# Sparse experts: each block scatters its results to token order, and the combine reads rows in place of gathering

**Profiler page.** The page is one execution under the profiler, slowest core; times in us unless marked ns, Lnnn a source line. Parts: engine busy times, 40 slices in busy tenths (PEclk is TensorE's granted clock), DMA queues, the critical chain, the costliest instruction groups (busy, mean ns, idle before and its releaser), DMA issues. The chain is left out here.

```text
span 1827.4 us, 39615 instructions
## 1 busy us (share of the span) xinstructions
PE 1507.1 (82%) x11666; PEld 1165.8 (64%) x11666; DVE 1256.5 (69%) x4545; ACT 1046.2 (57%) x3220; POOL 776.4 (42%) x1204
## 2 busy tenths in 40 slices
PE   0599999999999999994861999960179999599998
PEld 0488888898888888883530577750056667355554
DVE  5599999999999999996741655544456555544544
ACT  4588888888888888883430455540056767122222
POOL 0766666666666666662176000017556563000000
PEclk9899999999999999997885999995579999599999
DMA  7664000000000000001152334433310100000000
GB/s 279 200 191 107 12 0 0 0 0 0 0 0 0 0 0 0 0 2 53 42 165 98 91 118 122 123 98 104 102 36 22 28 21 7 3 1 12 12 11 11
DMA packets 73446, 94.64 MB, mean 52 GB/s; under 512 B 22778, under 2 KB 61050, under 8 KB 71830
## 3 DMA queue, kind: packets, MB, share of 16 engines
q1 hardware_dynamic: 67222, 76.85, 13.6%
q0 software_dynamic: 6144, 16.79, 2.8%
HBM read 62.41 MB, written 39.85 MB: 56 GB/s over the span
## 5 line engine op out<-in xcount | busy, mean ns | idle before, releaser
L666 ACT ACTIVATE prob<-bS,ntop 128x128 f32<-128x128 f32 x512 | 181.5, 369 | 49.2 <-DVE ntop L477 49.2
L574 POOL TENSOR_TENSOR rs<-ve,half 128x6 f32<-128x6 f32 x128 | 177.6, 1388 | 0.0
L1380 POOL DMA_INDIRECT f_xn<-by_row,f_rows x64 | 60.8, 950 | 246.5 <-DMA by_row<-f_yst 227.3
L450 DVE TENSOR_SCALAR qn<-qn,mv,rs 128x128 f32<-128x128 f32 x512 | 146.1, 348 | 6.4 <-POOL rs L574 4.7
L321 PE MATMUL bS<-kT,qT 128*128 128x128 f32 x1024 | 138.4, 279 | 12.6 <-ACT prob L666 12.3
L582 POOL TENSOR_SCALAR kv<-kv,rs,nb 128x128 f32<-128x128 f32 x256 | 132.4, 522 | 27.5 <-POOL nb L577 27.5
L297 PE MATMUL bq<-w,xq 128*128 128x256 f16 x1024 | 134.4, 275 | 7.2 <-DVE xq L422 7.2
L637 ACT ACTIVATE qT<-bqT,vecs 128x256 f32<-128x256 f32 x256 | 134.9, 596 | 3.4 <-PE bqT L281 3.4
L321 PEld LDWEIGHTS bS<-kT,qT 128*128 128x128 f32 x1024 | 126.0, 194 | 16.4 <-issue 14.2
L338 PE MATMUL bO<-pT,kv 128*128 128x256 f32 x512 | 131.9, 380 | 1.9 <-ACT pT L650 1.9
L355 PE MATMUL bY<-wproj,catq 128*128 128x256 f16 x1024 | 132.7, 273 | 0.8 <-DVE catq L497 0.8
(11 more groups left out here) (287 smaller groups left out, 4208.3 us busy)
## 6 DMA issues: line engine op xcount, KB each, us to landing
by_slot<-zeros SPq DMA_DIRECT2D x1, 10112.0 KB, 32.8
f_xblk<-by_slot SPq DMA_DIRECT2D x79, 128.0 KB, 2.2
by_row<-f_yst SPq DMA_DIRECT2D x79, 128.0 KB, 1.7
f_wstage<-by_expert SPq DMA_DIRECT2D x16, 480.0 KB
l_piece<-in_f_w SPq DMA_DIRECT2D x16, 312.0 KB, 2.9
wo_stage<-in_wproj SPq DMA_DIRECT2D x8, 512.0 KB, 4.1
by_expert<-in_f_w SPq DMA_DIRECT2D x18, 128.0 KB, 2.9
x<-in_x SPq DMA_DIRECT2D x1, 2048.0 KB, 8.3
```

Of the source, the lines that this page charges most:

```text
L450: done = nc.vector.tensor_scalar(qn[:, off % 4, h, :], qn[:, off % 4, h, :], mv[:, t, h, 0:1], rs[:, t, h:h + 1], ALU.subtract, ALU.mult)
L574: nc.gpsimd.tensor_tensor(rs[:, t, :], ve[:], r["half"][:, 0:6], ALU.pow).then_inc(rs_ready, 1)
L666: done = nc.scalar.activation(prob[:, t, h, :], bS[:, h, :], ACT.Exp, bias=ntop[:, t, h:h + 1], scale=SCALE, accum_out=total[:, t, h:h + 1])
```

**Starting point.**

- three runs: 1805.36, 1824.62, 1835.99 us; median 1824.62 us
- the profiled execution: 1829.83 us
- its span, first to last instruction: 1827.4 us
- mean granted TensorE clock in it: 0.925 of full speed
- expert stage, first to last copy of a result (L1190): 1053.1 to 1220.5 us
- combine, first gather to last statistics: 1223.5 to 1307.1 us

**Computes.**

```python
routing_probs = jax.nn.softmax(router_logits, axis=-1)
topk_w, topk_idx = jax.lax.top_k(routing_probs, K)          # K = 4
topk_w = topk_w / topk_w.sum(axis=-1, keepdims=True)
combine = (jax.nn.one_hot(topk_idx, E) * topk_w[..., None]).sum(1)
shared = _silu_mul(x @ shared_gate_up.T, SI) @ shared_down.T
shared = shared * jax.nn.sigmoid(x @ shared_gate_vec.T)
def step(acc, ew):
    w_gu, w_d, cw = ew
    h = _silu_mul(x @ w_gu.T, I)                             # I = 176
    return (acc + h @ w_d.T * cw[:, None], None)
```

**Modification.** Each block now sends its own results to where the combine will read them. A new DRAM tensor `by_pick` has a row for every (token, pick), in that order, and behind those a row for every padding slot.

- The rows of `by_slot` are 8 numbers wider (264 instead of 256, 1056 bytes): the token's four slots, and the four rows of `by_pick` to which its four picks go. `number` writes these into `xn` (one copy more on VectorE), and the dispatch carries them along. The fill of `by_slot` is two DMAs, zeros into the first 256 columns and a prepared tile `empty` (for each slot itself and its padding row) into the last 8.
- For each block VectorE compares the four slots of each row with the slot it stands in, times the four targets (`match`), adds the four up (`add_goal`) and casts the sum to an index (`take_goal`).
- POOL scatters `yst` by these indices into `by_pick`: 79 indirect DMAs. SP's stores and POOL's 64 gathers go.
- The combine is 16 plain DMAs of 512 KB, one per batch (each partition reads the 4 KB of its token's four picks), into four buffers; VectorE takes two batches at a time and alternates between them.
- The setup makes two index tiles more (`slot`, `goal`), and the start of the attention makes `empty`: a memset and two iotas on POOL ahead of the first statistics.

The core of the diff:

```diff
@@ number(): the slots and targets travel with the row
-                then(nc.vector.tensor_reduce(row[:], picked, AX, ALU.add))
-                nc.vector.tensor_copy(rows[:], row[:]).then_inc(s["rows_r"], 1)
+                nc.vector.tensor_copy(xn[:, :, D + K:D + 2 * K], goal)
+                then(nc.vector.tensor_reduce(xn[:, :, D:D + K], picked, AX, ALU.add))
+                nc.vector.tensor_copy(rows[:], xn[:, :, D:D + K]).then_inc(s["rows_r"], 1)
@@ SyncE
-            for i in range(NBLK + 7):
-                if i < NBLK:
-                    reach(sp, s["x_turned"], i - FETCH + 1)
-                    sp.dma_start(xblk[:, i % FETCH, :], by_slot[i * P:(i + 1) * P, :]).then_inc(x_loaded[i % FETCH], 16)
-                if i >= 7:
-                    n = i - 7
-                    sp.wait_ge(s["y_taken"], n + 1)
-                    sp.dma_start(by_row[n * P:(n + 1) * P, :], yst[:, n % FETCH, :]).then_inc(y_stored[n % FETCH], 16)
+            for i in range(NBLK):
+                reach(sp, s["x_turned"], i - FETCH + 1)
+                reach(sp, s["matched"], i - FETCH + 1)
+                sp.dma_start(xblk[:, i % FETCH, :], by_slot[i * P:(i + 1) * P, :]).then_inc(x_loaded[i % FETCH], 16)
+            for u in range(FETCH):
+                sp.wait_ge(y_stored[u], 16 * len(range(u, NBLK, FETCH)))
+            of_token = by_pick[0:B * S * K, :].rearrange("(b p k) d -> b p (k d)", b=B, k=K)
+            for b in range(B):
+                reach(sp, s["combined"], ((b - BACK) // 2 + 1) * 2 * K)
+                sp.dma_start(back[:, b % BACK].rearrange("p k d -> p (k d)"), of_token[b]).then_inc(y_back[b % BACK], 16)
@@ VectorE
+            def match(n):
+                dve.wait_ge(x_loaded[n % FETCH], 16 * (n // FETCH + 1))
+                reach(dve, s["goal_sum"], n - 1)
+                nc.vector.scalar_tensor_tensor(out=matched[:, n % 2, :], in0=xblk[:, n % FETCH, D:D + K], scalar=slot[:, n:n + 1],
+                                               in1=xblk[:, n % FETCH, D + K:D + 2 * K], op0=ALU.is_equal,
+                                               op1=ALU.mult).then_inc(s["matched"], 1)
+            def add_goal(n):
+                dve.wait_ge(s["matched"], n + 1)
+                reach(dve, s["goal_r"], n - 1)
+                nc.vector.tensor_reduce(goal_sum[:, n % 2:n % 2 + 1], matched[:, n % 2, :], AX, ALU.add).then_inc(s["goal_sum"], 1)
+            def take_goal(n):
+                dve.wait_ge(s["goal_sum"], n + 1)
+                reach(dve, y_stored[n % FETCH], stored_by(n))
+                nc.vector.tensor_copy(goes_to[:, n % FETCH:n % FETCH + 1], goal_sum[:, n % 2:n % 2 + 1]).then_inc(s["goal_r"], 1)
...
-            for b in range(B):
+            for b in range(0, B, 2):
+                for c in (b, b + 1):
+                    dve.wait_ge(y_back[c % BACK], 16 * (c // BACK + 1))
                 for k in range(K):
...
+                    for c in (b, b + 1):
+                        reach(dve, s["combined"], added[0] - 1 if k else added[0])
+                        nc.vector.scalar_tensor_tensor(out=x[:, c, :], in0=back[:, c % BACK, k, :], scalar=cwk[:, c, k:k + 1],
+                                                       in1=x[:, c, :], op0=ALU.mult, op1=ALU.add).then_inc(s["combined"], 1)
+                        added[0] += 1
+                for c in (b, b + 1):
+                    dve.wait_ge(s["combined"], added[0] - 1 + c - b)
+                    nc.vector.bn_stats(r["row_stats"][:, c, :], x[:, c, :])
@@ GpSimd
-            for u in range(FETCH):
-                pool.wait_ge(y_stored[u], 16 * len(range(u, NBLK, FETCH)))
-            for n in range(B * K):
-                b, k = n // K, n % K
-                reach(pool, s["combined"], n - ADD + 1)
-                nc.gpsimd.indirect_dma_start(xn[:, n % ADD, :], None, by_row,
-                                             bass.IndirectOffsetOnAxis(ap=rows[:, b, k:k + 1], axis=0)
-                                             ).then_inc(y_back[n % ADD], 16)
+            for n in range(NBLK):
+                pool.wait_ge(s["y_taken"], n + 1)
+                pool.wait_ge(s["goal_r"], n + 1)
+                nc.gpsimd.indirect_dma_start(by_pick, bass.IndirectOffsetOnAxis(ap=goes_to[:, n % FETCH:n % FETCH + 1], axis=0),
+                                             yst[:, n % FETCH, :], None).then_inc(y_stored[n % FETCH], 16)
@@ fill of by_slot, and what POOL makes for it at the start of the attention
-            sp.dma_start(by_slot.rearrange("(n p) d -> p n d", p=P),
-                         zeros[:].unsqueeze(1).broadcast_to([P, NBLK0, D])).then_inc(r["prepared"], 16)
+            into = by_slot.rearrange("(n p) d -> p n d", p=P)
+            sp.dma_start(into[:, :, 0:D], zeros[:].unsqueeze(1).broadcast_to([P, NBLK0, D])).then_inc(r["prepared"], 16)
+            sp.dma_start(into[:, :, D:ROW_W], empty[:]).then_inc(r["prepared"], 16)
...
+            nc.gpsimd.memset(empty[:], 0.0).then_inc(zeros_ready, 1)
+            pool.wait_ge(zeros_ready, 1)
+            nc.gpsimd.iota(empty[:, :, 0], [[P, NBLK0]], 0, 1, allow_small_or_imprecise_dtypes=True)
+            nc.gpsimd.iota(empty[:, :, K0], [[P, NBLK0]], PAD_ROWS0, 1, allow_small_or_imprecise_dtypes=True).then_inc(zeros_ready, 1)
```

More of the change, by code:

```diff
@@ L42 @@
 NBLK0 = blocks_at_most(E0, K0)
+ROW_W = D + 2 * K0
+PAD_ROWS0 = B * S * K0
 EPS = 1e-5
@@ L199, in attention0 @@
         zeros = m.sb("zeros", [P, D], F32)
+        empty = m.sb("empty", [P, NBLK0, 2 * K0], F32)
         zeros_ready = m.sem("zeros_ready")
@@ L263, in _ @@
                              out_weights[:, q * 4 * D:(q + 1) * 4 * D]).then_inc(wo_loaded[q % RING], 16)
-            sp.wait_ge(zeros_ready, 1)
-            prepare(sp, zeros)
+            sp.wait_ge(zeros_ready, 2)
+            prepare(sp, zeros, empty)
         @block.tensor
@@ L753, in normed_rows @@
         def normed_rows(n, u, j):
-            return keep["xn"][:, n * 2 + j, :] if keep else xn[:, u, j, :]
+            return keep["xn"][:, n * 2 + j, 0:D] if keep else xn[:, u, j, :]
         def over_pairs(eng, first, second):
@@ L997, in sparse_ffn @@
         assert FETCH * D == B * K * E
-        picked = xblk[:].rearrange("p f d -> p (f d)").rearrange("p (b k e) -> p b k e", k=K, e=E)
+        picked = xblk[:].rearrange("p f d -> p (f d)")[:, 0:B * K * E].rearrange("p (b k e) -> p b k e", k=K, e=E)
         shared_out = yst[:].rearrange("p f d -> p (f d)").rearrange("p (b k e) -> p b k e", k=K, e=E)
-        row = m.sb(f"{tag}_row", [P, B, K], F32)
+        matched = m.sb(f"{tag}_matched", [P, 2, K], F32)
+        goal_sum = m.sb(f"{tag}_goal_sum", [P, 2], F32)
+        goes_to = m.sb(f"{tag}_goes_to", [P, FETCH], U32)
+        back = xn[:].rearrange("p b d -> p (b d)")[:, 0:BACK * K * D].rearrange("p (u k d) -> p u k d", u=BACK, k=K)
         rows = m.sb(f"{tag}_rows", [P, B, K], U32)
         cwk = m.sb(f"{tag}_cwk", [P, B, K], F32)
-        passed = m.sb(f"{tag}_passed", [1, NBLK, E], U8)
+        passed = rest[:].rearrange("p b w -> p (b w)").bitcast(U8)[0:1, 0:NBLK * E].rearrange("p (n e) -> p n e", e=E)
         owner = m.sb(f"{tag}_owner", [1, NBLK], F32)
@@ L1019, in sparse_ffn @@
         y_stored = [m.sem(f"{tag}_ystored{i}") for i in range(FETCH)]
-        y_back = [m.sem(f"{tag}_yback{i}") for i in range(ADD)]
+        y_back = [m.sem(f"{tag}_yback{i}") for i in range(BACK)]
         block = ctx.enter_context(nc.Block())
@@ L1335, in _ @@
                     t = i % 2
+                    match(i)
                     dve.wait_ge(s["xh_r"], i + 1)
@@ L1348, in _ @@
                     n, t = i - 2, i % 2
+                    take_goal(n)
                     dve.wait_ge(s["hh_r"], n + 1)
@@ L1352, in _ @@
                                             ALU.subtract).then_inc(s["hl_r"], 1)
-            for b in range(B):
+            added = [0]
+            for b in range(0, B, 2):
+                for c in (b, b + 1):
+                    dve.wait_ge(y_back[c % BACK], 16 * (c // BACK + 1))
                 for k in range(K):
-                    n = b * K + k
-                    dve.wait_ge(y_back[n % ADD], 16 * (n // ADD + 1))
-                    if k > 0:
-                        dve.wait_ge(s["combined"], n)
-                    nc.vector.scalar_tensor_tensor(out=x[:, b, :], in0=xn[:, n % ADD, :], scalar=cwk[:, b, k:k + 1],
-                                                   in1=x[:, b, :], op0=ALU.mult, op1=ALU.add).then_inc(s["combined"], 1)
-                dve.wait_ge(s["combined"], (b + 1) * K)
-                nc.vector.bn_stats(r["row_stats"][:, b, :], x[:, b, :])
+                    for c in (b, b + 1):
[6 more added lines that the diff above has]
+                    nc.vector.bn_stats(r["row_stats"][:, c, :], x[:, c, :])
         @block.gpsimd
```

34 lines of the change are left out of this document (21 added, 13 removed).

**Estimate beforehand.** TensorE was taken to bound the expert stage and POOL's rate of starting gathers the combine. Combine -41.8 and attention start +0.8 gave -41, from 1829.8 or median 1824.6 to 1785 us; 8-in-10 range 1770 to 1814 us.

**Outcome.** The kernel now needs 1.6% less time.

The changed kernel takes 1783.9 us (median of ten executions, 1778.3 to 1793.0) and the kernel before, beside it on the same chips, 1834.1 us (ten, 1798.1 to 1843.6). The ratio of comparable executions is 0.984, 95% interval 0.978 to 0.990. That ratio sets the changed kernel against the quickest executions of the kernel before alone, whose times spread widely; by the medians it is 0.973. The kernel became faster; the interval does not settle whether by more than 2%. The profiled execution took 1786.25 us (span 1784.2) against 1829.83 (1827.4).

The account below looks back on a forecast made before the run.

Parts of the forecast that it names:

- my forecast: Whole kernel: 1785 us, within 1775 to 1792 us, given a chance of 0.60.
- the combine: Loads replace POOL's 64 gathers after the expert stage: end at 1265.3 instead of 1307.1 us, gain 41.8 us.
- the sign of being right: Combine: VectorE's last statistics 43 to 46 us after the last copy, loads landing 5 to 6 us after issue.
- the loads' lateness: Combine: loads, not VectorE, set the pace, 9.05 us per two pairs against 8.2 us of work.
- the reasoning about buffers: Combine: with four buffers, loads of pair p+2 start when pair p's multiply-adds are done, landing 9.05 us after p began.
- the prediction's bounds: Combine: VectorE needs 4.1 us a pair, at most 5.1 us if every op waits out its predecessor.
- Added in each block: Expert stage: three small VectorE ops, 0.54 us, bring VectorE to 1.72 of 2.146 us; hidden under TensorE, cost 0.
- POOL's scatter: Expert stage: one scatter a block, 0.963 us plus 0.3 between, 1.27 of 2.146 us; cost 0.
- the attention's start: Filling the pieces on POOL is not covered: first statistics 0.6 to 1 us late, 0.8 us in the sum.
- Rival 1: Combine: loads stay late with four buffers, gain only 30 us, 1795 us; chance 0.14.
- Rival 2: Expert stage: VectorE holds every scatter, POOL needs 2.53 against 2.146 us, gain falls to 11, 1814 us; chance 0.10.
- Rival 3: Expert stage: dispatch-like holes beside scatters; one of 43 us gives 1828 us, two 1871 us; chance 0.16.

Follow-up runs that it names:

- run 2: The changed kernel with two combine buffers of 512 KB instead of four; 1810.3 us.
- run 3: The changed kernel with the combine one batch at a time, each multiply-add waiting for the one before, instead of two batches interleaved; 1782.7 us.
- run 1: The changed kernel with the scatters kept but the combine again by 64 POOL gathers; 1837.4 us against 1834.4 for the kernel before, ratio 1.003.
- run 10: The kernel before the change, with a POOL pause after every eighth scatter of its dispatch; 1813.3 us.
- run 4: The changed kernel with three more small VectorE ops (128x4) in each block, results unused; 1792.5 us.
- run 6: The changed kernel with an added VectorE product of two SBUF operands (128x256) per block, right behind the compare, at the scatter's start; 1783.9 us.
- run 5: The changed kernel with an added VectorE product of two SBUF operands (128x256) per block, behind the first large op, in the scatter's middle; 1777.5 us.
- run 11: The changed kernel with three POOL pauses in the dispatch, after scatters 16, 32 and 48; median 1751.0 us, ratio 0.973 to the kernel before.
- run 8: The changed kernel with at most four scatters of the dispatch under way, without pauses; 1763.3 us.

**Why the prediction was right or wrong.**

**The number.** 1785 us was forecast and 1783.9 measured, and that they lie 1 us apart is luck: two errors met in it. The change gave more than I had summed, 48.6 us from the first copy on against 41.8; by the medians of ten it is 1834.1 - 1783.9 = 50.2 against 41. And the median that I started from (three runs, 1824.6) was 9.5 us below that of ten runs. From 1834.1 the same sum gives 1793, just outside the 1775 to 1792 us of my forecast.

**The step that was mis-sized: the combine.** I had 44.4 us from the last copy to the last statistics and it is 41.4, below the 43 to 46 us that I had named as the sign of being right; the loads landed after 3.4 to 6.0 us, median 4.3, not 5 to 6. Each piece was a little dear: until VectorE starts 9.0 us against 8.1 (a pair of loads lands in 4.93 us, not 5.5); a pair of work 4.1 against 3.96 us; and the loads' lateness, which I had at 9.05 - 8.2 = 0.85 us in each two pairs, was that only the first time and 1.3 us in all. Run 2 shows that the reasoning about buffers was right (28.3 us against 31 worked out with a landing of 4.93 us), run 3 that interleaving is worth 0.86 us a pair, where the prediction's bounds gave 1.0.

**The step that was missing: what follows the combine.** I let the stage behind it be as long as before. It is 4.3 us shorter by the statistics. In every run with plain loads and four buffers it took 66.8 to 68.2 us, with two buffers 70.1, with gathers 70.3 to 79.2. Its start goes by the kind of combine and not by its length. In all three traces with gathers (before, runs 1 and 10) the first work began 2.63 or 2.64 us after the statistics and stretched over 2.28 to 3.74 us; in all with plain loads it was 0.30 and 1.17 us, in run 2 as well, whose combine lasted 69.6 us:

```profile
1289.32 1.17 DVE L875 BATCH_NORM_AGGREGATE a1n_mv<-row_stats 128x2 f32<-128x6 f32 x16 [0.30 <-PEq L977]
```

That is 3.4 to 4.9 us for gathers, and it covers what the kernel before and run 1 lost there against the changed kernel (4.3 and 3.1 us). Why gathers delay it is not shown, nor what makes up the 2.9 us of run 2 and the rest of run 10.

**Added in each block.** The three small ops last 0.21 + 0.15 + 0.14 = 0.50 us against 0.54 forecast, but each overlaps a neighbour, and VectorE's busy time grew by 0.22 us a block only: 106.84/79 = 1.35 of 2.15 us, not the 1.72 that I had summed. It is hidden as said (blocks 2.150 us apart, run 4 with 0.34 us more no different). POOL's scatter came out at 0.962 + 0.3 us, and VectorE never waited for one to land. At the attention's start the first statistics' op now follows the fill of `zeros` by 44.64 - 43.34 = 1.30 us, against 0.88: 0.42 us, below the 0.6 to 1.0 forecast.

```profile
43.34 0.31 POOL L610 MEMSET zeros<- 128x256 f32 x1 [40.73 <-POOLq L2007]
...
44.64 0.21 POOL L566 TENSOR_TENSOR xve<-xmv,eps 128x1 f32<-128x1 f32 x1
```

**Rival 1**, late loads, fell: lateness 1.3 us. **Rival 2**, scatters held by VectorE's large ops, fell: each scatter of the expert stage runs beside an op with one operand in PSUM and none took over 0.971 us. The Trainium skill, page SBUF — State Buffer, section Who interferes with whom, says that a VectorE instruction with at most one SBUF input, outside the modes that use both ports, does not contend with GpSimd; the 79 scatters agree. By the same section one with two SBUF inputs contends with a GpSimd instruction that reads SBUF. The three long scatters of run 6 agree; in run 5, where the scatter was first, neither was held (scatter 0.96 us, product 0.42 us). **Rival 3**, holes, did not come in the expert stage. It was put down to the wrong thing, scatters as such: what takes the hole away is rest on POOL, 1.7 to 4.8 us after every 16 scatters (run 11). That the 0.9 us of rest in each 2.15 us keep it away in the expert stage is likely but was not tried. What the engines lack in the hole stays open.

**What to carry to other kernels.**

Where a stage is paced by one engine's rate of starting indirect DMAs, move the irregular side to a stage where that engine is idle, and the stage itself becomes plain loads; check that the small ops that this needs sit in the slack of the engine that sets the pace, chain by chain and not by busy share alone. When the profiled executions of one kernel differ by tens of us, find the landmark at which they part before judging a gain: measured from the expert stage on, the runs with the changed combine agree to about 3 us, and from the start only to some 15. Where scatters follow one another for tens of us beside other engines' work and these slow down, try a few pauses on POOL.

**What the runs showed of the hardware that was not expected.**

In the dispatch POOL's scatters, 1.27 us apart where VectorE does not hold one, bring TensorE, VectorE and ScalarE nearly to a stop 30 to 50 us after the first, for 25 to 51 us (longest single wait of each run), and three pauses of 1.7 to 4.8 us undo it; in run 8 the onset moved to about 972 us. The matmuls that still ran in the changed kernel's hole were about 2.8 us apart. The 64 gathers of the combine before, as close together, did nothing of the kind to VectorE, the one engine that worked beside them: past the first gathers it never stood longer than 0.9 us. The Trainium skill, page Runtime: NRT & Kernel Launch, section Instruction fetch mechanics, says that each sequencer fetches its next instructions through a DMA queue of its own and that the cost is mostly hidden. Instructions that come late would thus be one cause to think of. The DMA queues (packets, MB, share) of the changed kernel from 950 to 1000 us, then the instruction queues of the timed run 11 in the same stretch, and of the kernel before in its hole, 954 to 994 us:

```profile
q0 software_dynamic: 1681, 4.73, 25.9%
q1 hardware_dynamic: 208, 0.54, 4.0%
```

```profile
q8 instruction: 2, 0.03, 0.2%
q14 instruction: 1, 0.01, 0.1%
```

```profile
q14 instruction: 2, 0.02, 0.1%
```

No instruction packet moved in the hole of the changed kernel and three moved without it. In the hole of the kernel before two moved, at 956 and 963 us, and yet its engines stood until 992 us and then went on without another before 1014 us. Engines that stand also ask for none, so these rows do not say which came first; they speak against late instructions more than for them, and no run here settles it.

A scatter is held by VectorE only at its start, and for a little less than what the product of two SBUF operands has left: one that started with 1.19 us of it left took 2.02 us, in the changed kernel again, with 0.39 left 1.22 (run 6), and with such a product wholly inside 0.96 (run 5). And a multiply-add of 128x256 that waits for the one before it costs 0.52 us, while two interleaved chains run at 0.41.
